# The low half of the values in a linear-attention stage: from VectorE to a TensorE subtraction in PSUM and a ScalarE copy

### What does this kernel compute?

```python
Q = (x @ Wq + bq).reshape(Bsz, Tlen, 16, 64)
K = (x @ Wk + bk).reshape(Bsz, Tlen, 16, 64)
V = (x @ Wv + bv).reshape(Bsz, Tlen, 16, 64)
Qp, Kp = relu(Q), relu(K)
Qc, Qs = Qp * cosw, Qp * sinw
Kc, Ks = Kp * cosw, Kp * sinw
# for every token, in order
S_cos = S_cos + kc[..., :, None] * v[..., None, :]
S_sin = S_sin + ks_[..., :, None] * v[..., None, :]
num = einsum('bhi,bhij->bhj', qc, S_cos) + einsum('bhi,bhij->bhj', qs, S_sin)
den = sum(qc * z_cos + qs * z_sin)       # z: running sums of kc, ks
out = num / maximum(den, 1e-06)
```

### Which lines change?

The high half is taken by ScalarE as before. Then TensorE multiplies it by minus the identity (scaled) and accumulates into the same PSUM bank, so that the bank holds what the high half left over; a ScalarE copy with a scale writes that as the low half. The subtraction on VectorE goes. On TensorE the new matmul stands after the output projection and ahead of the next step's scores; on ScalarE the copy stands after `q_high`. The scale of the query, key and value weights goes from 2^14 to 2^9 and the scale of reading the bank from 2^-19 to 2^-14.

```diff
-FEATURE = 2.0 ** -19
+QKV_SCALE = 2.0 ** 9
+FEATURE = 2.0 ** -14
...
+        def rest_of_v(pe, hp, s):
+
+            pe.wait_ge(a["v_hi_done"], s + 1)
+            nc.tensor.matmul(ps_pj[(5 * hp + 4) % 2].rearrange("p (c f) -> p c f", f=DH), minus_i[:], v_hi[:, :, 0:DH],
+                             start=False, stop=True, skip_group_check=True).then_inc(a["v_rest"], 1)
...
             project_tok(pe, 0, 0, 0, 1)
+            rest_of_v(pe, 0, 0)
...
                     if n > 0:
                         project_out(NHP - 1, last_step(n - 1))
+                if hp < NHP - 1:
+                    rest_of_v(pe, hp + 1, s + 1)
+                else:
+                    if n < NBLK - 1:
+                        rest_of_v(pe, 0, s + 1)
...
+            def v_low(hp, s):
+                act.wait_ge(a["v_rest"], s + 1)
+                nc.scalar.activation(v_lo[:, :, 0:DH], ps_pj[(5 * hp + 4) % 2].rearrange("p (c f) -> p c f", f=DH), ACT.Copy,
+                                     scale=FEATURE).then_inc(a["v_lo_done"], 1)
...
             q_high(0)
+            v_low(0, 0)
...
                         ahead(n, hp, lambda to: q_high(s + 1))
+                        ahead(n, hp, lambda to: v_low(to, s + 1))
...
-            def v_low(hp, s):
-                v.wait_ge(a["v_hi_done"], s + 1)
-                nc.vector.scalar_tensor_tensor(
-                    v_lo[:, :, 0:DH], ps_pj[(5 * hp + 4) % 2].rearrange("p (c f) -> p c f", f=DH), FEATURE,
-                    v_hi[:, :, 0:DH], ALU.mult, ALU.subtract).then_inc(a["v_lo_done"], 1)
...
                 ahead(n, u, hp, lambda u_, to: k_low(s + 1))
-                ahead(n, u, hp, lambda u_, to: v_low(to, s + 1))
...
-            v_low(0, 0)
...
-            link(v, nc.vector.tensor_scalar(s_w[:, at], rpow2[:, at], 2.0 ** 14, None, ALU.mult))
+            link(v, nc.vector.tensor_scalar(s_w[:, at], rpow2[:, at], QKV_SCALE if col == W_QKV else 2.0 ** 14, None,
+                                            ALU.mult))
...
+            nc.vector.tensor_scalar(minus_i[:], ident[:], -1.0 / FEATURE, None, ALU.mult)
```

More of the change, by code:

```diff
@@ L130, in build @@
         rank = sb("rank", [P, E])
+        minus_i = sb("minus_i", [P, P], F16)
         largest = sb("largest", [P, 9])
@@ L288, in build @@
         names = ("pq_done pk_done pv_done q_evac q_trig_done q_hi_done q_lo_done k_trig_done k_hi_done "
-                 "k_lo_done v_hi_done v_lo_done sc_done probs_done probs_hi_done probs_lo_done st_done st_step "
+                 "k_lo_done v_hi_done v_rest v_lo_done sc_done probs_done probs_hi_done probs_lo_done st_done st_step "
                  "s_ready s_hi_done s_lo_done o_done den_step o32_done otr_done "
```

### Where does the old version spend its time?

One profiled execution on the slowest core, in us unless ns is written; L12 is line 12 of the kernel. 1 busy time (PEld: TensorE's weight loads), 2 busy tenths in 40 slices (PEclk: granted clock), 3 DMA queues, 4 the chain that ended last, 5 costly groups with the idle time before them and its releaser, 6 DMA issues.

```text
span 1325.8 us, 32789 instructions
## 1 busy us (share of the span) xinstructions
PE 926.0 (70%) x12808; PEld 753.3 (57%) x12808; DVE 1061.2 (80%) x2172; ACT 677.8 (51%) x950; POOL 765.7 (58%) x635
## 2 busy tenths in 40 slices
PE   4204978778876877877877887877978777767800
PEld 3203967666665655655655665655756567666700
DVE  7886766888899999899999998999998666447734
ACT  2113746556655655655655665645756464545500
POOL 2277627517767557557556564557978612766154
PEclk9999998999989999999999998988989888979865
DMA  9322424310000000000000000000000012233131
GB/s 331 128 92 88 126 68 106 84 45 6 10 6 7 8 6 8 7 6 7 8 6 2 2 2 2 2 2 17 14 13 14 29 53 69 85 113 100 54 87 52
DMA packets 69508, 61.77 MB, mean 47 GB/s; under 512 B 8304, under 2 KB 60016, under 8 KB 69104
## 3 DMA queue, kind: packets, MB, share of 16 engines
q1 hardware_dynamic: 60448, 42.64, 10.3%
q0 software_dynamic: 8192, 16.79, 4.1%
q10 hardware_dynamic: 720, 0.23, 0.1%
HBM read 30.80 MB, written 28.84 MB: 45 GB/s over the span
## 4 chain that ended last, share of the span: by engine, by line
DVE 38%; PE 22%; POOL 15%; issue 15%; ACT 8%; DMA 1%; DVEq 0%; POOLq 0%; ACTq 0%; SPq 0%
POOL xs L634 7%; DVE arena_a L1209 5%; DVE arena_c L1214 4%; PE bank L963 3%; DVE arena_b L1257 3%; ACT arena_b L1131 3%; DVE xn_new L424 2%; DVE arena_c L1273 2%; POOL arena_b L663 2%; PE bank L965 2%; PE bank L964 2%; PE bank L740 2%; DVE arena_c L1218 2%; PE bank L742 2%; PE bank L741 2%
## 5 line engine op out<-in xcount | busy, mean ns | idle before, releaser
L634 POOL DMA_INDIRECT xs<-xhl,slot_idx x128 | 154.5, 1207 | 102.7 <-issue 56.5
L800 ACT ACTIVATE arena_c<-bank,s_pre 128x1024 f32<-128x1024 f32 x92 | 102.6, 1115 | 204.0 <-PE bank L742 203.9
L1361 POOL TENSOR_TENSOR arena_a<-arena_a 128x1024 f16<-128x1024 f32 x64 | 139.0, 2171 | 55.5 <-ACT arena_a L1137 54.9
L1343 POOL TENSOR_TENSOR arena_a<-arena_b,trig_rows 128x512 f32<-128x512 f32 x128 | 160.1, 1271 | 6.8 <-issue 6.8
L825 DVE SCALAR_TENSOR_TENSOR arena_c<-arena_c,s_h 128x1024 f16<-128x1024 f32 x92 | 128.8, 1400 | 30.3 <-ACT arena_c L805 30.3
L1137 ACT ACTIVATE arena_c<-arena_a 128x1024 f16<-128x1024 f32 x64 | 67.6, 1057 | 164.3 <-DVE arena_a L1209 164.3
L663 POOL DMA_INDIRECT arena_b<-ys,slot_idx x96 | 106.9, 1113 | 75.5 <-DMA ys<-arena_b 47.9
L755 PE MATMUL bank<-wdn_hi,arena_c 128*128 x736 | 135.3, 226 | 20.1 <-DVE arena_c L825 20.1
L740 PE MATMUL bank<-arena_b,wup_hi 128*128 128x256 f16 x368 | 107.4, 292 | 59.2 <-DVE arena_b L821 59.2
L756 PE MATMUL bank<-wdn_hi,arena_c 128*128 x736 | 135.1, 226 | 0.0
L757 PE MATMUL bank<-wdn_lo,arena_c 128*128 x736 | 134.9, 225 | 0.0
(11 more groups left out here) (224 smaller groups left out, 3755.9 us busy)
## 6 DMA issues: line engine op xcount, KB each, us to landing
arena_b<-xs SPq DMA_DIRECT2D x92, 128.0 KB
ys<-arena_b SPq DMA_DIRECT2D x92, 128.0 KB
xs<-arena_c SPq DMA_DIRECT2D x2, 3072.0 KB, 18.4
arena_a<-in_w_up SPq DMA_DIRECT2D x1, 2048.0 KB, 13.0
arena_b<-in_w_down SPq DMA_DIRECT2D x1, 2048.0 KB, 13.5
xs<-xhl,slot_idx POOLq DMA_INDIRECT x128, 2.3
out_x<-x_tok SPq DMA_DIRECT2D x8, 256.0 KB, 2.6
arena_b<-ys,slot_idx POOLq DMA_INDIRECT x96
```

What stands on the lines that cost most here:

```text
L634: nc.gpsimd.indirect_dma_start(d["xs"][half], bass.IndirectOffsetOnAxis(slot_idx[:, half, choice, t:t + 1], axis=0), xhl[:, half, t, :], N ...
L1343: i = nc.gpsimd.tensor_tensor(q_trig[h], q_relu[h], trig_rows[:, bass.ds(u * BLK, BLK)], ALU.mult)
L1361: nc.gpsimd.tensor_tensor(q_lo, arena_a[:, 0:2 * BLK], q_hi, ALU.subtract).then_inc(a["q_lo_done"], 1)
```

### What were the times without the change?

| what | value |
|---|---|
| median of 3 runs | 1333.52 us (1325.23 to 1334.07) |
| the profiled execution's own time | 1327.57 us |
| span in the trace, mean granted TensorE clock | 1325.8 us, 0.921 |
| busy in the whole span | PE 926.0, DVE 1061.2, ACT 677.8, POOL 765.7 us |
| attention stage, 302 to 1041 us | 739 us, DVE 674.20 busy, ACT 433.84 |
| `v_low` on DVE (L1223), 64 times | 684 ns median |
| bias matmul with 512 columns (L992), between 460 and 960 us | 392 ns mean |
| matmul of the output product, 128x65 (L963), same stretch | 203 ns mean |

### Faster or slower?

The kernel now needs 1.4% less time.

The changed kernel takes 1313.28 us (median of 4 runs, 1312.41 to 1314.64) against 1333.24 us before: a ratio of 0.9862, with a 95% interval of 0.9828 to 0.9896. It is faster by 1.4%. The profiled execution took 1312.41 us; between the two traces the span shrank by 15.2 us, less than the 20 us of the medians, since the profiled execution of before, at 1327.57 us, was one of the quick ones.

The account below looks back on a forecast made before the run. VectorE was taken to set the attention stage's pace (busy 674 of 739 us). 50 steps x 0.2 us plus 14 x 0.55 us, about 18 us, gave 1316 us against 1333.5, range 1302 to 1331.

Parts of the forecast that it names:

- other VectorE work ahead of the masking keeps the full 0.6 us, 14 steps x 0.55 us: Attention stage: about 14 of 64 steps have other VectorE work before the masking and should keep the full 0.6 us.
- the stretches at half clock: Attention stage: at half TensorE clock scores are longer and end later, taking a little of the gain; no size given.
- 50 plain steps x 0.2 us: Attention stage: 50 steps without other VectorE work ahead of the masking gain 0.2 us each.
- the scores would then bind: Step shown: VectorE, free at about 706.8, would wait for scores ending at 707.00, so only some 0.3 us are gained.
- the hold of the scores behind the new matmul: Ahead of the scores on TensorE: the new matmul needs the high half and pushes the scores by 0.1 to 0.2 us.
- The way to the slower side: New matmul holds up scores, low half later behind query copy: 0.25 us lost per step, 1349 us; slower by over 1%: 0.10.

### Why the time came out as forecast, and the sum did not hold term by term

The forecast was 1316 us with a range of 1302 to 1331, the measured time 1313.28 us. The total was right, and that was in part luck: two of its terms were off in opposite directions and cancelled, and the main cause was not in it.

**The main cause, missed: some two fifths to a half of the gain is the end of a collision between VectorE and GpSimd.** In seven of the 64 steps VectorE splits a block of normalised rows into a high and a low half, from two SBUF inputs, right after the low half of the values. Before the change it met GpSimd's subtraction of the query halves there, and in five of the seven steps it took 2.23 to 3.12 us instead of 0.68 and ended some 0.55 us after GpSimd's operation; the mean of the seven was 2169 ns. With the low half taken off VectorE the split starts ahead of GpSimd and takes 679 ns. The intervals between the maskings of these seven steps and the next lost 11.4 us, of 17.75 us for the whole stage; 10.9 of the 11.4 us lie in the five steps that collided, and the two others lost 0.25 us each. Two runs show that this is the cause and no by-product. With only the split moved ahead of the low half, in the kernel before and with the same VectorE work, the time fell from 1333.29 to 1324.02 us (ratio 0.9889 to 0.9952), 9.3 us; in the traces the stage alone fell by 6.65 us. With the change undone in these seven steps alone it rose from 1313.28 to 1324.54 us, and the stage by 7.3 us.

The Trainium skill, "SBUF — State Buffer", section "SBUF: two separate sides", states that a VectorE operation with two SBUF inputs and a GpSimd operation that reads SBUF lock a shared pair of ports against each other, and that the loser is blocked for the whole instruction. This trace agrees: the split (two SBUF inputs) went from 679 to over 2,200 ns, GpSimd's own operation from 2.13 to 2.51 us where it lost, and the low half of the values, with one input in PSUM, took 678 to 689 ns in all 64 cases. Which of the two went first did not follow the recorded starts in three of the five collisions, as the last section says.

**Step "other VectorE work ahead of the masking keeps the full 0.6 us, 14 steps x 0.55 us": mis-sized.** It forecast 7.7 us, and these 14 gained 12.1. The seven steps with the split gained 11.4 us, for the reason above: the step counted VectorE's work as a fixed length, when that length hung on where it stood beside GpSimd. The seven with the addition of the attention output gained 0.7 us together. In three of them (blocks 5 to 7, granted clock 1.00) the masking waited for no scores, before or after, and the gain was 0.60 to 0.74 us each, as forecast. In the four others (blocks 1 to 4) TensorE had sat idle for about 5 us and went on at a granted clock of 0.50 (1.2 GHz). There the new matmul took 0.63 us (0.39 at 1.00) and the scores behind it 1.8 to 2.1 us (1.16 at 1.00; at 0.50 they took 2.1 before the change too), so that VectorE waited 0.8 to 1.1 us for them, against 0.09 before, and the intervals grew by 0.23 to 0.52 us. The prediction named the stretches at half clock and gave them no price. The masking in the first of the four, after the change:

```profile
397.80 1.29 DVE L1255 TENSOR_TENSOR arena_b<-bank,decay 128x512 f32<-128x512 f32 x2 [1.11 <-PE bank L1041]
```

**Step "50 plain steps x 0.2 us": half that.** The other 49 intervals gained 5.6 us, 0.11 us each on average; in block 0 an interval went from 9.59 to 9.48 us. Elsewhere the mean hides much: the changes run from 2.4 us shorter to 2.3 us longer. A part of that, not priced here, is the low half of the masked scores, another VectorE operation with two SBUF inputs, held in 14 of 63 cases before and 11 after (92.4 and 89.3 us busy together). That the scores would then bind was right: VectorE's wait for them grew from 2.2 to 41.3 us. The forecast put the hold of the scores behind the new matmul at 0.1 to 0.2 us. At the turn that it was read from, that is about so (outputs done at 695.07, scores started 0.26 us later, against 0.15 us before). In a plain step of block 0 the high half comes later: the outputs are done at 332.43 and the scores start at 333.06, 0.63 us later.

**But the hold is not what limits a plain step.** Without the new matmul, and with the ScalarE copy kept, a plain step of block 0 took the same 9.48 us, and TensorE's wait for the copy in the whole stage grew from 2.6 to 18.7 us. With neither it took 9.02 us. The scores behind the new matmul and the copy behind the query copy end at nearly the same moment (334.22 and 334.17 us in one such step of the changed kernel), so taking away the matmul alone gains nothing there; the copy was not taken away alone. Over the whole kernel the run without the matmul was 5.6 us faster than the changed kernel, with overlapping intervals; where that comes from, if it is real, was not settled.

**The way to the slower side** (scores held by the new matmul and the low half later on ScalarE, for 1349 us) came half true: the scores were held, but the low half was not late, since the wait of TensorE's weight loads for it fell from 31.9 to 2.6 us.

**Outside the stage the traces differ by little.** The first masking came 1.6 us later (303.90 to 305.55 us). That is within what executions vary: with the split alone moved, in a program that is the same up to there, it came at 308.74 us. So the stage, and not the span, is what is compared between the traces here. The part behind the last masking took 0.9 us longer (284.1 to 285.0 us), against 284.0 us with the split alone moved; why was not looked for.

### What carries over to other kernels?

Before pricing an operation that leaves VectorE, look at the operations behind it for groups whose mean is far over what their shape costs elsewhere in the same trace: such a mean can tell of a collision with GpSimd, the timelines of both engines show whether it is one, and here a shift of some 0.6 us ended it. In such a case try moving the operation in its own engine's order first; here that gave 9.3 us with no work taken away. Look at stretches of lower granted clock by themselves: a gain that holds at full clock can turn into a loss there, as in four steps here. When work is moved to other engines, ask for each of the new steps alone, and for both together, whether it releases the next stage; two that end at the same time can hide each other.

### What did the runs show of the hardware that was not expected?

- A VectorE operation of 128x512 elements with both inputs in SBUF took 0.68 us alone and up to 3.12 us beside a GpSimd subtraction of 128x1024 elements, and then ended 0.55 us after that one. The time it was held is counted as busy time in the profile, not as idle time.
- GpSimd's gather does not hold it in this way: with the split moved ahead, the split of block 3 took 0.68 us at 657.79 us, in the middle of a gather (656.95 to 658.80 us).
- In three of the five collisions the recorded start of the split lies 0.43 us ahead of that of GpSimd's subtraction (655.00 and 655.43 us), and it lost all the same. Which moment decides was not tried.
- A VectorE operation can be held through more than one of GpSimd's: the low half of the masked scores, 1.23 us by its median, once took 6.70 us before (901.41 to 908.11 us) and 7.10 us after, through five GpSimd operations with hardly a gap between them (901.26 to 907.02 us before), and ended 1.09 us after the last of them.
